# Two graph layers: the attention denominators folded into the weights as a logarithm, features projected by head ahead of the products

**Trace summary.** How to read it: one execution, slowest core, us unless ns; L and a number is a source line. 1 busy time by engine, 2 the same in 40 slices (tenths; PEclk the granted TensorE clock), 3 DMA queues, 4 the chain that set the end, 5 groups by cost and what they waited for, 6 DMA issues and landing times.

```text
span 430.4 us, 3748 instructions
## 1 busy us (share of the span) xinstructions
PE 388.9 (90%) x1239; PEld 170.9 (40%) x1239; DVE 274.5 (64%) x517; ACT 268.4 (62%) x308; POOL 28.4 (7%) x33
## 2 busy tenths in 40 slices
PE   2999999999973997999999879998799999999990
PEld 2633333644421432444334334433344444445440
DVE  0544441153389887797779988789994586435256
ACT  1365554036886999999998877767975542221015
POOL 1000001000000004000000400002100002001012
PEclk9999999899997998999999989999999999999997
DMA  7979889913706764555223474220222237734003
GB/s 271 373 277 321 303 325 373 415 59 116 279 0 231 264 202 161 195 195 196 86 85 99 184 305 171 97 65 35 97 73 99 97 98 318 268 109 185 0 0 98
DMA packets 22509, 76.63 MB, mean 178 GB/s; under 512 B 2610, under 2 KB 6854, under 8 KB 16082
## 3 DMA queue, kind: packets, MB, share of 16 engines
q1 hardware_dynamic: 21578, 75.87, 48.6%
q10 hardware_dynamic: 904, 0.44, 0.4%
HBM read 75.24 MB, written 1.07 MB: 177 GB/s over the span
## 4 chain that ended last, share of the span: by engine, by line
PE 62%; DVE 18%; ACT 14%; issue 4%; DMA 1%; SPq 0%; POOLq 0%; POOL 0%; DVEq 0%; ACTq 0%
PE ps L1700 17%; PE ps L1745 13%; PE ps L1589 11%; ACT arena L715 7%; DVE arena L1228 6%; ACT arena L708 4%; PE ps L1613 4%; DVE arena L1214 3%; PE ps L1671 2%; PE ps L1716 2%; PE ps L1714 2%; ACT arena L686 2%; PE ps L1720 2%; PE ps L1579 2%; DMA xT<-in_xT 1%
## 5 line engine op out<-in xcount | busy, mean ns | idle before, releaser
L1700 PE MATMUL ps<-arena,x_nat 128*128 128x512 f32 x384 | 177.4, 608 | 13.0 <-DVE arena L1228 11.2
L1228 DVE TENSOR_TENSOR arena<-arena,ring 128x1536 f32<-128x1536 f32 x64 | 112.4, 1756 | 12.3 <-ACT arena L715 12.0
L1700 PEld LDWEIGHTS ps<-arena,x_nat 128*128 128x128 f32 x384 | 72.5, 194 | 105.7 <-issue 85.4
L715 ACT ACTIVATE arena<-arena,top_bias 128x1536 f32<-128x1536 f32 x64 | 100.6, 1571 | 15.0 <-DVE arena L1214 12.5
L708 ACT ACTIVATE arena<-arena,depth_col 128x512 f32<-128x512 f32 x88 | 60.1, 710 | 15.2 <-PE ps L1700 14.7
L1214 DVE TENSOR_SCALAR arena<-arena,depth_col 128x512 f32<-128x512 f32 x104 | 47.3, 488 | 26.3 <-PE ps L1700 24.5
L1745 PE MATMUL ps<-ring,supT 128*128 128x512 f32 x128 | 57.9, 592 | 0.0
L1589 PE MATMUL ps<-ring,x_nat 128*128 128x512 f32 x96 | 48.0, 638 | 0.0
L640 ACT ACTIVATE arena<-ring 128x2048 fp8e4<-128x2048 f32 x16 | 30.4, 1909 | 26.8 <-DVE ring L1005 23.2
L1745 PEld LDWEIGHTS ps<-ring,supT 128*128 128x128 f32 x128 | 23.9, 190 | 28.2 <-issue 28.2
L1008 DVE TENSOR_SCALAR arena<-ring 128x2048 bf16<-128x2048 f32 x16 | 19.6, 1226 | 19.8 <-PE ps L1599 19.7
(11 more groups left out here) (141 smaller groups left out, 304.2 us busy)
## 6 DMA issues: line engine op xcount, KB each, us to landing
ring<-in_adjT SPq DMA_DIRECT2D x48, 1024.0 KB, 5.1
ring<-in_adj SPq DMA_DIRECT2D x16, 1024.0 KB, 6.9
arena<-rden_rows SPq DMA_DIRECT2D x4, 768.0 KB, 4.0
xT<-in_xT SPq DMA_DIRECT2D x1, 1024.0 KB, 5.7
arena<-in_diag_row SPq DMA_DIRECT2D x1, 1024.0 KB, 6.9
out<-arena SPq DMA_DIRECT2D x3, 256.0 KB, 2.3
out<-arena SPq DMA_DIRECT2D x2, 128.0 KB, 1.9
arena<-in_gat_WT SPq DMA_DIRECT2D x1, 192.0 KB, 2.3
```

The costliest lines, as they stand in the source:

```text
L715: nc.scalar.activation(weights[:, b % ESLOT, :, :], weights[:, b % ESLOT, :, :], ACT.Exp, bias=top_bias[:, 0:1], scale=-1.0).then_inc(S["e ...
L1228: V.tensor_tensor(weights[:, e, :, :], weights[:, e, :, :], adj_block.unsqueeze(1).broadcast_to([P, HEADS, BANK]), ALU.mult).then_inc(S["w ...
L1700: last = mm(ps[:, acc_bank(c, h), :], x_nat[:, j, :], weights[:, j % ESLOT, h, :], start=j == 0, stop=j == NB - 1, skip_group_check=True)
```

**Old kernel.**

| what | value |
|---|---|
| profiled execution, its time / its span | 432.17 us / 430.4 us |
| TensorE busy, share of the span | 388.9 us, 90% |
| VectorE busy | 274.5 us, 64% |
| ScalarE busy | 268.4 us, 62% |
| GpSimd busy | 28.4 us, 7% |
| score projections on TensorE before the first stage (L1579) | 7.0 us busy, 32 matmul instructions |
| first product with the row blocks (L1589) starts | 16.18 us |
| first products of the main loop wait for the weights of L1228, the first at | 121.0 us |
| last weights of the main loop (L1228) start | 362.2 us |
| reciprocal of the denominators (L1248) | 3.4 us, once |
| divisions at the chunks' ends (L1240) | 7.5 us, 12 operations |

**Computes.**

```python
def _gat_head(h, node_adj, edge_adj, W, a):
    hW = h @ W
    hp = (node_adj > 0).astype(hW.dtype) @ hW
    hm = (node_adj < 0).astype(hW.dtype) @ hW
    e_plus = leaky_relu(concatenate([hp, hm], axis=1) @ a, ALPHA)[:, 0]
    ...
    att = softmax(where(edge_adj > 0, e_plus[None, :], NEG_INF), axis=1)
    return att * edge_adj @ hW
...
node_support = node_adj_norm @ h
edge_output = _gru_cell(node_support, h, ...)
edge_support = (sum of _gat_head over the 3 heads) / HEADS
node_output = _gru_cell(edge_support, h, ...)
x = _layernorm(x + de[:, None] * edge_output + dn[:, None] * node_output)
h = x @ W.T + b
A = adj + eye;  r = A.sum(axis=1) ** -0.5
x = _layernorm(x + (r[:, None] * A * r[None, :]) @ h)
```

**Change tried.**

- The denominators of all rows are turned into columns by TensorE (row_denominators), their logarithm is found by a guess from the bits of the number and two corrections with exponentials (log_guess, log_better), the level of the row is subtracted, and the result is stored to memory and loaded back spread over all partitions (lse_row, 768 KB a chunk). The weights come out divided by the denominator; the division, the reciprocal and max_row are gone.
- TensorE projects the features of each node block with the three matrices once (gat_product, 128 x 384, into gat_x): blocks 0 to 7 ahead of the first row block, blocks 8 to 15 after the edge gates. All 48 products of a chunk go into one accumulator, and the three matmuls "s" of each chunk are gone.
- Scores and projections are held in four strips of 32 partitions: 4 wide matmuls for the score projections in place of 16 small ones, 4 for the column scores in place of 16. The rings of the first stage hold 8 row blocks in place of 4.
- ScalarE takes row sums of 8 tiles before and between the bounds and the first edge gates, two more before the main loop, and the last six in chunk 0; before, six were taken ahead of the loop and five in each of chunks 0 and 1.
- Of the three clamps of a block VectorE takes two in chunk 0 and one later (before: one or two, by the block); ScalarE takes the rest.
- The gates of a chunk alternate between two PSUM banks in place of one and are placed closer together.
- The tail normalises in groups of 8, 4 and 4 tiles, and VectorE takes the last two tiles.

```diff
+FRONT = 8
+CELLS = NC * HEADS
+CELL_LAG = 3
 LOOKAHEAD = 2
-CELL_LAG = 2
+EARLY_TILES = [4, 5, 6, 7, 0, 1, 2, 3]
+SUMS_AT = {10: 1, 11: 4, 12: 7, 13: 9, 14: 11, 15: 13}
...
-    uses = [(0, "W", 4), (1, "L0", 8), (1, "L1", 9), (1, "L2", 10)]
+    uses = [(0, "W", 4)]
...
-        uses.append((c, "nH", first + 1))
-        uses += [(c, "s", first + 3), (c, "nR", first + 5), (c, "nI", first + 6), (c, "nZ", first + 7)]
-        if c + 2 < NC:
-            uses += [(c + 2, f"L{h}", first + 8 + h) for h in range(HEADS)]
-        uses.append((c, "Ttotal", first + 12))
+        uses += [(c, "nH", first + 1), (c, "nR", first + 2), (c, "nI", first + 3), (c, "nZ", first + 4),
+                 (c, "Ttotal", first + 10)]
...
-TAIL_AT = [(3, "nH", 0), (2, "Tproj", 1), (3, "s", 5), (3, "nR", 8), (3, "nI", 9), (3, "nZ", 11), (3, "Ttotal", 17),
-           (3, "Tproj", 22)]
+TAIL_AT = [(3, "nH", 0), (2, "Tproj", 1), (3, "nR", 2), (3, "nI", 4), (3, "nZ", 5), (3, "Ttotal", 13), (3, "Tproj", 19)]
...
 PIECES = [(0, 4), (4, 8), (8, 12), (12, 14), (14, 16)]
-
...
-def acc_bank(c, h):
-
-    return HEADS * (c % 2) + h
+GROUPS = [(0, 8), (8, 12), (12, 16)]
+VECTOR_TILES = 2
+
+
+def acc_bank(c):
+
+    return c % 2
...
+def clamp_heads(b):
+
+    if b < NB:
+        return HEADS - 1
+    return 1
...
+                sp.wait_ge(S["lse_ready"], 1)
+                sp.dma_start(t["lse_rows"].rearrange("q (k m) -> (q k) m", k=TPC), lse_out).then_inc(S["lse_stored"], 16)
+                sp.wait_ge(S["lse_stored"], 16)
+                rows_of(0)
+                rows_of(1)
+                sums_tile(12)
+                sums_tile(13)
+                diagonal_of(0)
+                diagonal_of(1)
+                sums_tile(14)
+                square(1, 0)
+                sums_tile(15)
...
+            nc.scalar.activation(u_rows, ps[:, 5, :], ACT.Copy).then_inc(S["u_out"], 1)
+            for j in range(FRONT):
+                gat_rows(j)
...
+            def early_sums(first, last):
+
+                for n in range(first, last):
+                    act.wait_ge(loads[n % RING], 16 * (ROW_LOADS + 1 + n // RING))
+                    need(act, S["early_sum"], n)
+                    column_sums(EARLY_TILES[n], n % RING, sum_out).then_inc(S["early_sum"], 1)
...
+            early_sums(0, 2)
             act.wait_ge(S["const_ready"], 3)
             act.wait_ge(S["term_step"], 2)
             nc.scalar.activation(table, table, ACT.Exp, bias=top_bias[:, 0:1], scale=-1.0).then_inc(S["term_exp"], 1)
 
+            early_sums(2, 4)
...
+            early_sums(4, 6)
             act.wait_ge(S["gate_ready"], 1)
             edge_out(0)
...
-                                                    bias=depth_col[:, HEADS * j + h:HEADS * j + h + 1])
+                    for h in range(clamp_heads(b), HEADS):
+                        column = HEADS * position(j) + h
+                        last = nc.scalar.activation(weights[:, j % ESLOT, h, :], lse_row[:, c % 2, h, :], ACT.Relu,
+                                                    bias=row_depth[:, column:column + 1])
                     last.then_inc(S["other_depth"], 1)
 
                 def block_exp(b):
                     act.wait_ge(S["depth"], b + 1)
                     act.wait_ge(S["other_depth"], b + 1)
                     nc.scalar.activation(weights[:, b % ESLOT, :, :], weights[:, b % ESLOT, :, :], ACT.Exp,
-                                         bias=top_bias[:, 0:1], scale=-1.0).then_inc(S["exp_block"], 1)
-
-                def first_levels():
-                    for h in range(HEADS):
-                        act.wait_ge(S["level_mm"], h + 1)
-                        nc.scalar.activation(max_row[:, 0, h, :], ps[:, h, :], ACT.Copy).then_inc(S["row_level"], 1)
+                                         scale=-1.0).then_inc(S["exp_block"], 1)
+
...
+                def support(c):
+
+                    act.wait_ge(S["block_done"], NB * (c + 1))
+                    if c:
+                        act.wait_ge(S["cell_mm"], cell_index(c - 1, "nZ") + 1)
+                    nc.scalar.activation(sup, ps[:, acc_bank(c), :], ACT.Copy, scale=1.0 / HEADS).then_inc(S["acc_read"], 1)
...
                 edge_candidate(0)
-                for i in range(RING):
-                    sums_tile(i)
+                sums_tile(8)
                 edge_out(1)
-                first_levels()
+                log_exp(0)
+                log_exp(1)
+                edge_candidate(1)
+                lse_rows()
+                edge_out(2)
+                edge_candidate(2)
+                edge_out(3)
+                edge_candidate(3)
+                for j in range(FRONT, NB):
+                    gat_rows(j)
+                sums_tile(9)
                 other_depths(0)
                 other_depths(1)
                 block_exp(0)
-                edge_candidate(1)
-                edge_out(2)
-                block_exp(1)
-                edge_candidate(2)
-                edge_out(3)
-                sums_tile(4)
-                edge_candidate(3)
-                sums_tile(5)
                 act.wait_ge(S["edge_vec"], EDGE_OPS * NC)
...
+                    for i, at in SUMS_AT.items():
+                        if at == b:
+                            sums_tile(i)
...
                 def depths(b):
 
                     c, j = block_of(b)
-                    if b == 0:
-                        dve.wait_ge(S["row_level"], HEADS)
-                    elif j == 0:
-                        dve.wait_ge(S["bank_read"], cell_index(c, "L2") + 1)
+                    if j == 0:
+                        dve.wait_ge(lse_in[c % 2], 16 * (c // 2 + 1))
                     need(dve, S["block_done"], b - ESLOT + 1)
-                    for h in range(vector_heads(j)):
-                        last = V.tensor_scalar(weights[:, j % ESLOT, h, :], max_row[:, c % 2, h, :],
-                                               depth_col[:, HEADS * j + h:HEADS * j + h + 1], 0.0, ALU.add, ALU.max)
+                    for h in range(clamp_heads(b)):
+                        column = HEADS * position(j) + h
+                        last = V.tensor_scalar(weights[:, j % ESLOT, h, :], lse_row[:, c % 2, h, :],
+                                               row_depth[:, column:column + 1], 0.0, ALU.add, ALU.max)
                     last.then_inc(S["depth"], 1)
...
-                def divide(c):
-
-                    dve.wait_ge(S["rden_in"], 16 * (c + 1))
-                    for h in range(HEADS):
-                        if h < HEADS - 1:
-                            dve.wait_ge(S["acc_done"], (HEADS - 1) * c + h + 1)
-                        else:
-                            dve.wait_ge(S["block_done"], NB * c + NB)
-                        V.tensor_tensor(rden_row[:, h, :], ps[:, acc_bank(c, h), :], rden_row[:, h, :],
-                                        ALU.mult).then_inc(S["acc_read"], 1)
-
-                def invert():
+                def log_guess():
 
                     dve.wait_ge(S["den_mm"], 1)
-                    V.tensor_scalar(den_inv, ps[:, LEVEL_BANK, :], TINY, None, ALU.max).then_inc(S["den_step"], 1)
-                    dve.wait_ge(S["den_step"], 1)
-                    V.reciprocal(den_inv, den_inv).then_inc(S["den_step"], 1)
+                    V.tensor_scalar(den_cols[:, :, :], den_psum, TINY, None, ALU.max).then_inc(S["log_step"], 1)
+                    dve.wait_ge(S["log_step"], 1)
+                    bits = den_cols[:, :, :].rearrange("p q k -> p (q k)").bitcast(I32)
+                    V.tensor_copy(log_cols[:, :], bits).then_inc(S["log_step"], 1)
+                    dve.wait_ge(S["log_step"], 2)
...
-                    final_moments(n, first, last)
-                    if n:
-                        shift_piece(n - 1, *PIECES[n - 1])
-                first, last = PIECES[-1]
-                dve.wait_ge(S["pow2_done"], len(PIECES))
-                for i in range(first, last):
+                    final_stats(first, last)
+                    for g, (start, end) in enumerate(GROUPS):
+                        if end == last:
+                            final_moments(g, start, end)
+                            if g:
+                                shift_piece(g - 1, *GROUPS[g - 1])
+                shift_piece(len(GROUPS) - 1, *GROUPS[-1])
+                for i in range(NB - VECTOR_TILES, NB):
...
 
+            def gat_product(j):
+
+                if j < FRONT:
+                    need(pe, S["gat_out"], j - 1)
+                    bank = ps[:, 7 * (j % 2), 0:HEADS * P]
+                else:
+                    need(pe, S["gat_out"], j - 1 if j > FRONT + 1 else 0)
+                    bank = ps[:, j % 2, 0:HEADS * P]
+                mm(bank, xT[:, j * P:(j + 1) * P], gatW[:, :, :].rearrange("p h f -> p (h f)"), start=True,
+                   stop=True).then_inc(S["gat_mm"], 1)
+
+            sum_weights()
+            projections()
+            pe.wait_ge(S["gat_in"], 16)
```

(125 more changed lines are left out.)

542 lines of the change are left out of this document (315 added, 227 removed).

**Forecast.** ScalarE paces chunk 0, is nearly level with TensorE later and becomes the pace in chunks 1 to 3; TensorE never rests in the tail. Gains 2.7 + 7 + 1 + 5 + 3.7 = 19 of 434.8 us; forecast 417, range 406 to 427.

**Outcome.** New time over old: 0.965, so faster.

The kernel after takes 418.2 us (median of 4, 416.8 to 419.6), the kernel before 433.4 us beside it (median of 4): ratio 0.965, 95% interval 0.961 to 0.969, 15.2 us faster. Runs more than 1.5% above the fastest of the same kernel are called slow and are left out of every comparison here. The profiled executions have spans of 430.4 and 417.2 us, 13.2 us apart.

A forecast was written before the change was run, and what follows sets the result against it.

The forecast's parts named there:

- the terms up to the first block of chunk 1: Forecast gains before chunk 1: column scores 2.7 us, start of the loop 7 us, chunk 0 1 us.
- those behind it: Forecast gains from chunk 1 on: chunks 1 to 3 5 us, tail 3.7 us.
- The projections off TensorE: In the loop or the tail: the "s" projections removed from TensorE, 11.0 us, 2.7 per chunk.
- Chunks 1 to 3: Main loop: TensorE loses 7.7 us of projections, ScalarE becomes the pace beside gates; 5 us won.
- the tail: After the loop, where TensorE never rests: 2.7 us of "s" and about 1 us at the end.
- two clamps on ScalarE in every block: Chunks 1 to 3: a block costs ScalarE 3.0 us, giving back the 10 us of row sums that leave.
- The eight head projections ahead of the first row block: Before the loop: about 0.65 us each, taking the time that the narrower score projections free.
- The shorter column scores: Before the bounds: about 2.7 of 3.7 us removed from TensorE on the path.
- The start of the loop: Steady stream starts near 131 us instead of near 138, after edge work and the logarithm's memory trip; 7 us won.
- stand where TensorE waited before the loop: The other eight head projections, before the loop: about 0.65 us each, counted as nothing.
- Chunk 0's pace: Chunk 0, paced by ScalarE: about 3.0 us a block against 3.1 before; 1 us won.
- The tail's groups of 8, 4 and 4: At the end of the tail: about 1 us won.

**Why the prediction was right, and where its sum was not.**

The kernel was forecast at 417 us and takes 418.2. The direction and the projections' part were foreseen. That the total came so close is luck: the terms up to the first block of chunk 1 were forecast to win 10.7 us and won nothing in the profiled executions, and those behind it were forecast at 8.7 and won 13.2.

**The main cause.** In the profiled executions the gain lies wholly behind the first block of chunk 1: 246.8 us became 233.6 there, and the 183.6 us before it stayed. The part shown most plainly is the twelve projections of 128x512 that left TensorE: twelve such matmuls put back into the kernel after cost 7.5 us (425.7 against 418.2), and 9.1 us in the stages behind block 16.

The second part is ScalarE's row sums, of which five left chunk 1. Put back there, with divisions back on VectorE in every chunk, they cost 8.8 us (427.0), of which 5.9 stand in chunk 1; the divisions alone cost 0.6, 0.0 and 0.6 us in the other stages. The change as a whole won only 1.7 us in chunk 1, since it also moved 11 clamps there onto ScalarE.

The third part was found in the traces and not isolated by a run. In the kernel before TensorE waited 2.8 and 2.3 us at the first node gate of chunks 2 and 3, until VectorE had read the single PSUM bank of the gates. In the kernel after this wait is gone. It stays gone (0.0 us) with the divisions and row sums put back, and with the clamps shared as before, so none of these removed it. What is left as its cause is the two banks and new placement of the gates, and the level matmuls, which used the same bank and are gone; no run separates them.

With projections, divisions and row sums all back the kernel took 429.6 us, still 4 to 5 us less than the kernel before. From block 16 on it took 246.5 us against 246.8, but chunk 1 was 4.3 us longer than before and chunks 2 and 3 were 3.4 and 3.9 shorter, so the three loads do not explain the gain stage by stage. The costs overlap where two engines are nearly level: in chunk 1 the fuller one hides the other's load. In the kernel before, with two of each three projections left out, the whole kernel won 5.8 us by the medians and 3.4 by the profiled executions, and chunk 1 nothing.

**The projections off TensorE** were forecast at 2.7 us per chunk on the path. That held for the most part: 1.9 to 2.7 us per stage came back when they were put back.

**Chunks 1 to 3** were forecast to win 5 us and won 12.7 by the windows, about 2 of them the tail's; **the tail** was forecast to win 3.7 and won 0.5, or 2.7 by the start of TensorE's last block of products. The step that failed: that two clamps on ScalarE in every block give back what the row sums' leaving frees, so that ScalarE becomes the pace. That describes chunk 1, which won 1.7. In chunks 2 and 3 no row sum stood before, and ScalarE had room (45.3 of 59.3 us and 40.4 of 64.2 in the kernel before). With the clamps added it had 47.1 of 54.1 and 44.6 of 58.4; in chunk 3 TensorE was busy 58.1 of the 58.4 us. Of the 11.0 us won in chunks 2 and 3, 3.8 are the projections by what they cost put back, 5.1 were waits at the first gates, to which the forecast gave no term, and about 2 belong to the tail. The clamps do cost something: with their old sharing the part behind block 16 took 229.1 us, 4.5 less. What the smaller items gave there (six level matmuls of 0.38 us and their copies, the shorter exponential) was not tried.

**The eight head projections ahead of the first row block** were counted at about 0.65 us each, fitting into the time that the narrower score projections free. They did not: the score projections went from 7.0 to 1.9 us, but the eight took 7.4, and the first product with a row block started at 18.2 us in place of 16.0. It did no harm, for the last one ended at 70.4 us in place of 71.1.

**The shorter column scores**, 2.7 us, were real: 3.7 us of matmuls became 1.0 and the first edge gate started 5.4 us sooner. They did not reach the loop. ScalarE, in its fixed order, took row sums ahead of the edge gates and waited 1.3 and 1.6 us for their tiles, and the last edge gate ended 0.8 us later than before. How much of this is the row sums' and how much the logarithm's steps, which stand between the gates too, was not tried. The forecast subtracted the saving without following the next engine in the chain.

**The start of the loop** was forecast near 131 us, 7 us won. The first weights came at 137.9 us, those of the second block at 140.3 in place of 135.9, 4.4 lost. The step that failed is that the eight head projections "stand where TensorE waited before the loop, so I count them as nothing". TensorE did wait there, 7.1 us before its first product of the loop; but the projections' copies stand in ScalarE's order ahead of the first exponential, and the start depended on ScalarE. Without the eight projections and copies the first exponential followed the last edge tanh after 3.7 us in place of 9.2, so together they held it back by 5.5 us, and the kernel took 411.3 us. The way of the logarithm through memory, the other suspect, was done by 129.9 us.

**Chunk 0's pace** was forecast to win 1 us: 3.0 us a block against 3.1. From block 1 to block 16 it won 4.4 us: 43.3 against 47.7. The old sharing of the clamps put back made chunk 0 3.1 us longer; where the rest comes from was not tried.

The exponential was forecast at its old 1.57 us and takes 1.48. It lost a bias that was a column of 128 values. The Trainium skill, page "ScalarE: Activation LUTs", section "What ACT_TABLE_LOAD costs", says that each such pointer operand adds about 93 ns; the rows of the two kernels agree, 1571 ns and 1478 ns for the same 128x1536. Over the 64 exponentials that is 6.1 us of ScalarE time (100.6 to 94.5).

**The tail's groups of 8, 4 and 4** were forecast at about 1 us. From the end of the last product matmul with the adjacency matrix to the end of the span it is 11.1 us before (419.3 to 430.4) and 10.9 after (406.3 to 417.2). So these groups gave 0.2 us, and the rest of the tail's gain is the last projection: put back with the others it made that stage 2.6 us longer.

**What to carry to other kernels.**

When work is moved to where an engine waits, follow its output too: the copy out of PSUM stands in another engine's fixed order, and if that engine starts the next stage, the copy is on the path. Where two engines have nearly the same load in a stage, relief of one is worth little alone; look per stage which of them is fuller, and relieve both. To price a removed load, put it back alone as work that nothing reads and compare stage by stage; the stages show where it counts, which the total hides. Such work restores a load and not a wait, and equal totals can hide stages that differ, so look in the trace of the kernel before also for waits that no load explains.

**What was not expected of the hardware.**

- An exponential over 128x1536 float32 takes 1478 ns with an immediate bias and 1571 ns with a bias column, 93 ns more.
- Four float32 matmuls of 128x512 with 32 columns each, into four strips of 32 partitions, took 1.94 us together as the score projections, where a full one takes 0.86 us later in the kernel. An instruction of them took 1057 ns and four ran at once, so by these times the four took little longer than one would have; they stood at 8.4 us, where instructions ran slower (four of 128x384 right behind took 2.93 us, the next twelve 4.46). The 16 small ones before (128x128 stationary, 6 columns moving) took 7.0 us for the same numbers.
- The start of the loop wandered with no edit ahead of it: the first weights came at 137.9, 136.0, 135.0, 138.5 and 135.1 us in the profiled runs of five kernels whose code up to there was the same but for the sharing of clamps. ScalarE waits ahead of the edge gates for row sum tiles from memory (3.6, 1.3 and 1.6 us in the kernel after); that this is the cause was not shown.
- The clock of TensorE took back a saving. With two of three projections left out of the kernel before, chunk 3 stayed at 64.2 us: the granted clock there was 0.97 in place of 1.00, and the twelve product instructions behind a wait of 2.3 us took 6.85 us in place of 5.15.
